# Two graph layers on eight cores: dense memory layout of the partial transfers, an earlier joint epilogue and two attention tiles in the fourth block

**Profiler page.** The page is one execution under the profiler, slowest core; times in us unless marked ns, Lnnn a source line. Parts: engine busy times, 40 slices in busy tenths (PEclk is TensorE's granted clock), DMA queues, the critical chain, the costliest instruction groups (busy, mean ns, idle before and its releaser), DMA issues.

```text
span 1349.7 us, 15870 instructions; the slowest of 8 cores (1338.5 to 1349.7 us)
## 1 busy us (share of the span) xinstructions
PE 1309.1 (97%) x5471; PEld 991.1 (73%) x5471; DVE 1128.3 (84%) x1407; ACT 978.3 (72%) x1156; POOL 102.6 (8%) x136
## 2 busy tenths in 40 slices
PE   6999999999999999999999999999999999999995
PEld 4666767677777777777777777777777777777772
DVE  2776678898988898988888888888888888898986
ACT  4888886877676767676777777777767676767663
POOL 1111110301010101010000001010101010101011
PEclk9999999999999999999999999999999999999998
DMA  8999999999999999999999999999999999999950
GB/s 239 311 326 321 316 305 334 308 328 323 314 312 314 308 325 310 325 319 321 315 328 310 320 317 336 317 337 321 329 326 320 332 317 334 322 336 323 338 194 19
DMA packets 65743, 416.77 MB, mean 309 GB/s; under 512 B 7454, under 2 KB 9600, under 8 KB 19456
## 3 DMA queue, kind: packets, MB, share of 16 engines
q1 hardware_dynamic: 65664, 415.78, 94.4%
HBM read 415.11 MB, written 0.64 MB: 308 GB/s over the span
## 4 chain that ended last, share of the span: by engine, by line
PE 81%; DMA 8%; DVE 4%; ACT 3%; issue 2%; SPq 1%; POOL 0%; ACTq 0%; DVEq 0%
PE bank L537 21%; PE bank L532 21%; PE bank L533 21%; PE bank L584 13%; DMA area_r<-in_adj 8%; PE bank L514 3%; DVE adj_lo L655 2%; ACT adj_hi L957 1%; PE bank L568 1%; PE bank L556 1%; PE bank L496 1%; DVE prob L805 1%; ACT mask_out L964 1%; SPq L415 0%; SPq L391 0%
## 5 line engine op out<-in xcount | busy, mean ns | idle before, releaser
L655 DVE TENSOR_TENSOR adj_lo<-area_r,adj_hi 128x1024 fp32r<-128x1024 f32 x723 | 871.5, 1234 | 179.9 <-ACT adj_hi L957 165.0
L957 ACT CAST adj_hi<-area_r 128x1024 fp32r<-128x1024 f32 (+1 forms) x743 | 752.3, 1033 | 330.1 <-PE bank L537 215.2
L532 PE MATMUL bank<-adj_hi,h_hi 128*128 128x512 f32 (+1 forms) x1465 | 605.6, 414 | 3.2 <-ACT adj_hi L957 3.0
L533 PE MATMUL bank<-adj_hi,h_lo 128*128 128x512 f32 (+1 forms) x1465 | 565.2, 387 | 0.0
L537 PE MATMUL bank<-adj_lo,h_hi 128*128 128x512 f32 (+1 forms) x1465 | 447.5, 388 | 4.2 <-DVE adj_lo L655 3.6
L532 PEld LDWEIGHTS bank<-adj_hi,h_hi 128*128 128x128 f32 x1465 | 276.1, 188 | 73.4 <-issue 14.7
L533 PEld LDWEIGHTS bank<-adj_hi,h_lo 128*128 128x128 f32 x1465 | 276.2, 189 | 64.1 <-issue 13.2
L537 PEld LDWEIGHTS bank<-adj_lo,h_hi 128*128 128x128 f32 x1465 | 271.4, 188 | 67.9 <-DVE adj_lo L655 12.8
L584 PE MATMUL bank<-prob,area_x 128*128 128x512 f32 (+2 forms) x474 | 181.7, 521 | 6.1 <-ACT area_x L1028 3.0
L584 PEld LDWEIGHTS bank<-prob,area_x 128*128 128x128 f32 (+1 forms) x474 | 88.0, 191 | 96.3 <-issue 87.6
L487 POOL TENSOR_TENSOR x_acc<-x_acc,area_x 128x128 f32<-128x128 f32 (+1 forms) x79 | 73.7, 933 | 1059.3 <-ACT area_x L1000 1024.9
(11 more groups left out here) (89 smaller groups left out, 325.0 us busy)
## 6 DMA issues: line engine op xcount, KB each, us to landing
area_r<-in_adj SPq DMA_DIRECT2D x361, 1024.0 KB, 8.3
area_r<-in_adj SPq DMA_DIRECT2D x19, 768.0 KB, 7.5
area_r<-in_adj_narrow SPq DMA_DIRECT2D x19, 544.0 KB, 7.3
area_x<-in_item_t SPq DMA_DIRECT2D x19, 256.0 KB, 8.1
x_t<-in_x_t SPq DMA_DIRECT2D x19, 256.0 KB, 9.0
area_r<-in_adj_narrow SPq DMA_DIRECT2D x1, 408.0 KB, 6.0
out<-area_r SPq DMA_DIRECT2D x1, 320.0 KB
out<-area_r SPq DMA_DIRECT2D x1, 256.0 KB
```

The source lines that it names most:

```text
L532: nc.tensor.matmul(acc, h_hi[:, t, :], mine, start=t == 0 and not whole_steps(g), stop=False)
L533: nc.tensor.matmul(acc, h_lo[:, t, :], mine, start=False, stop=False)
L655: nc.vector.tensor_tensor(low[rows, b, 0:n], raw[rows, g % RAW, lo:lo + n], adj_hi[rows, b, 0:n].bitcast(F32), ALU.subtract).then_inc(lo_m ...
L957: nc.scalar.copy(adj_hi[:, b, 0:n], raw[:, g % RAW, lo:lo + n]).then_inc(hi_made, 1)
```

**Old kernel.**

| what | value |
|---|---|
| median of 3 runs | 1354.8 us (1353.19 to 1355.27) |
| profiled execution: its own time | 1351.59 us |
| its span, slowest core | 1349.7 us (cores 1338.5 to 1349.7) |
| mean granted TensorE clock of the cores | 0.993 to 0.997 of full speed |
| TensorE matmuls busy | 1309.1 us, 97% |
| VectorE busy | 1128.3 us, 84% |
| ScalarE busy | 978.3 us, 72% |
| GpSimd busy | 102.6 us, 8% |
| HBM read | 415.11 MB, 308 GB/s over the span |
| share of TensorE in the chain that ended last | 81% |

**Reference program.**

```python
def layer0(user, item, adj):        # adj is 10000 x 10000, features 128
    h = item @ W_item.T + b_item
    b = user @ W_user.T + b_user
    return relu(adj @ h + b)

def layer1(h, adj):
    Wh = h @ W
    e = leaky_relu(Wh @ a[:128] + (Wh @ a[128:]).T, negative_slope=0.2)
    attention = softmax(where(adj > 0, e, -9e15), axis=1)
    return elu(attention @ Wh)

x = layernorm(x + layer0(x, item_feat, adj))
x = layernorm(x + layer1(x, adj))
```

**Modification.** The last chunk of each block, the parts of the item matrix and the blocks of x become tensors (or leading dimensions) of their own in memory, so that every transfer reads one stretch without gaps. In the fourth block the pieces of the joint epilogue move to earlier chunks, `own_rows` goes from VectorE to ScalarE, the right factors of the first tiles begin at chunk 14 instead of 19, and chunks 15 and 19 take an attention tile each.

```diff
@@ -178,9 +178,9 @@
     slots, b = {}, 0
-    for k in range(FIRST + 1, NB):
-        for c in (1, 5, 9, 13, 17):
-            if b < first_tile(k - 1) or (k, c) == (NB - 1, 17):
+    for k in range(FIRST, NB):
+        for c in (1, 5, 9, 13, 17) if k > FIRST else (15, 19):
+            if k <= FIRST + 1 or b < first_tile(k - 1) or (k, c) == (NB - 1, 17):
                 slots[place(k, c)] = b
@@ -190,12 +190,12 @@
 FIRST_PAIRS = -(-FIRST_TILES // 2)
-RIGHT_SLOTS = {**{place(FIRST, NCH - 1) + 3 * j: j for j in range(FIRST_PAIRS)},
+RIGHT_SLOTS = {**{place(FIRST, 14) + 3 * j: j for j in range(FIRST_PAIRS)},
                **{place(k + 1, 17 + i): 2 * k + i for k in range(FIRST, NB - 1) for i in range(2)}}
...
 
-def two_graph_layers(nc, adj, adj_narrow, item_t, x_t_in, w_item_t, w_user_t, w_att, w_att_t, a_in, b_item, b_user, out):
+def two_graph_layers(nc, adj, adj_last, adj_narrow, adj_narrow_last, item_t, item_last, x_t_in, x_narrow, w_item_t, w_user_t, w_att, w_att_t, a_in, b_item, b_user, out):
     with ExitStack() as ctx:
@@ -243,6 +243,7 @@
         eps_col = sb("eps_col", [P, 1])
+        minus_one = sb("minus_one", [P, 1])
         table_warm = sb("table_warm", [P, 1])
@@ -387,7 +388,10 @@
                 n = steps_of(c) * width_of(k)
-                src = adj_narrow[c, :, 0:n] if k == NARROW else adj[k - (k > NARROW), c, :, 0:n]
+                if c < NCH - 1:
+                    src = adj_narrow[c] if k == NARROW else adj[k - (k > NARROW), c]
+                else:
+                    src = adj_narrow_last if k == NARROW else adj_last[k - (k > NARROW)]
                 sp.dma_start(raw[:, g % RAW, 0:n], src).then_inc(adj_loaded[g % RAW], 16)
@@ -395,13 +399,13 @@
                 n = steps_of(part) * P
-                sp.dma_start(item[:, part % ITEM_RING, 0:n], item_t[:, part * CH * P:part * CH * P + n]).then_inc(item_loaded[part % ITEM_RING], 16)
+                sp.dma_start(item[:, part % ITEM_RING, 0:n], item_t[part] if part < NCH - 1 else item_last).then_inc(item_loaded[part % ITEM_RING], 16)
 
...
                 w = width_of(k)
-                sp.dma_start(x_t[:, k % XT, 0:w], x_t_in[:, column_of(k):column_of(k) + w]).then_inc(x_loaded[k % XT], 16)
+                sp.dma_start(x_t[:, k % XT, 0:w], x_narrow if k == NARROW else x_t_in[k - (k > NARROW)]).then_inc(x_loaded[k % XT], 16)
 
@@ -434,6 +438,7 @@
             nc.gpsimd.memset(ident, 0.0).then_inc(constants_made, 1)
+            nc.gpsimd.memset(minus_one[:, :], -1.0)
             nc.gpsimd.memset(eps_col[:, :], LN_EPS).then_inc(constants_made, 1)
@@ -601,11 +606,11 @@
                     user_term(k)
-                if k == FIRST and 4 <= c < 4 + FIRST:
-                    z_rows(c - 4)
+                if k == FIRST and 2 <= c < 2 + FIRST:
+                    z_rows(c - 2)
                 if k > FIRST and c == 4:
                     z_rows(k - 1)
-                if k == FIRST and c == 16:
+                if k == FIRST and c == 11:
                     spread_scores()
@@ -761,11 +766,6 @@
                                         ts[:, 0:OWN, 1:2].to_broadcast([P, OWN, P]), ALU.mult).then_inc(s_diag_made, 1)
-
-            def own_rows():
-                dve.wait_ge(rows_made, FIRST)
-
-                nc.vector.tensor_scalar(x1_own[:, :, :], x1[:, 0:OWN, :], -1.0, None, ALU.add).then_inc(own_copied, 1)
 
@@ -836,19 +836,17 @@
                 if k == FIRST:
-                    if 3 <= c < 3 + FIRST:
-                        residual(c - 3)
-                    if 7 <= c < 7 + FIRST:
-                        row_stats(c - 7)
+                    if 1 <= c < 1 + FIRST:
+                        residual(c - 1)
+                    if 4 <= c < 4 + FIRST:
+                        row_stats(c - 4)
+                    if c == 8:
+                        scores(0)
+                    if c == 9:
+                        own_scores()
                     if c == 12:
-                        scores(0)
+                        ab_columns(0)
                     if c == 13:
-                        own_scores()
-                    if c == 16:
-                        own_rows()
-                    if c == 17:
-                        ab_columns(0)
-                    if c == 18:
                         cap_scores()
@@ -1011,6 +1009,11 @@
 
+            def own_rows():
+                act.wait_ge(rows_made, FIRST)
+
+                nc.scalar.activation(x1_own[:, :, :], x1[:, 0:OWN, :], ACT.Identity, bias=minus_one[:, 0:1]).then_inc(own_copied, 1)
+
             def own_factors():
@@ -1041,16 +1044,17 @@
                 if k == FIRST:
-                    if c == 2:
-                        for first in range(FIRST):
-                            relu(first)
+                    if c < FIRST:
+                        relu(c)
+                    if c == 7:
+                        deviation(0)
+                    if 8 <= c < 8 + FIRST:
+                        rows(c - 8)
                     if c == 11:
-                        deviation(0)
-                    if 13 <= c < 13 + FIRST:
-                        rows(c - 13)
-                    if c == 15:
                         columns(0)
-                    if c == NCH - 1:
+                    if c == 12:
+                        own_rows()
+                    if c == 14:
                         own_factors()
@@ -1131,16 +1135,24 @@
         whole = np.concatenate([by_chunk[..., 0:at_narrow], by_chunk[..., after:]], axis=-1).reshape(NCH, CH, P, NB - 1, IB)
+        tiles = np.ascontiguousarray(whole.transpose(3, 0, 2, 1, 4))
+        narrow = np.ascontiguousarray(by_chunk[..., at_narrow:after].transpose(0, 2, 1, 3))
+        x_t = x[columns].T
+        x_whole = np.concatenate([x_t[:, 0:at_narrow], x_t[:, after:]], axis=1)
         item_t = np.zeros((D, STEPS * P), np.float32)
...
 
-            "adj": np.ascontiguousarray(whole.transpose(3, 0, 2, 1, 4)).reshape(NB - 1, NCH, P, CH * IB),
-            "adj_narrow": np.ascontiguousarray(by_chunk[..., at_narrow:after].transpose(0, 2, 1, 3)).reshape(NCH, P, CH * LAST_W),
-            "item_t": item_t,
-            "x_t": np.ascontiguousarray(x[columns].T),
+            "adj": np.ascontiguousarray(tiles[:, 0:NCH - 1]).reshape(NB - 1, NCH - 1, P, CH * IB),
+            "adj_last": np.ascontiguousarray(tiles[:, NCH - 1, :, 0:LAST_STEPS]).reshape(NB - 1, P, LAST_STEPS * IB),
+            "adj_narrow": np.ascontiguousarray(narrow[0:NCH - 1]).reshape(NCH - 1, P, CH * LAST_W),
+            "adj_narrow_last": np.ascontiguousarray(narrow[NCH - 1, :, 0:LAST_STEPS]).reshape(P, LAST_STEPS * LAST_W),
+            "item_t": np.ascontiguousarray(item_t[:, 0:(NCH - 1) * CH * P].reshape(D, NCH - 1, CH * P).transpose(1, 0, 2)),
+            "item_last": np.ascontiguousarray(item_t[:, (NCH - 1) * CH * P:]),
+            "x_t": np.ascontiguousarray(x_whole.reshape(D, NB - 1, IB).transpose(1, 0, 2)),
+            "x_narrow": np.ascontiguousarray(x_t[:, at_narrow:after]),
             "w_item_t": np.ascontiguousarray(w_item.T),
```

**Effect.** The kernel now needs 0.67% less time.

| | before | after |
|---|---|---|
| median | 1354.8 us (1353.19 to 1355.27) | 1345.2 us (1344.82 to 1346.52) |
| ratio | | 0.9933, 95% interval 0.9921 to 0.9944 |
| profiled execution: its own time | 1351.59 us | 1344.95 us |
| its span, slowest core | 1349.7 us | 1343.2 us |

The change is worth 9.6 us. The profiled execution of before was 1.6 us faster than the fastest timed one, so the two traces hold 6.6 us of it; 3 us lie in executions that left no trace. On another chip the same two kernels took 1348.04 and 1341.78 us, 6.3 us apart (last experiment).

The account below looks back on a forecast made before the run. The prediction took transfers to bound the first 200 us and the fourth block, and TensorE the stretch from about 290 us. Sum: 1354.8 - 4.2 (two blocks) + 1.5 (fourth block) - 1 (layout) = about 1351 us, range 1346.0 to 1355.5.

Parts of the forecast that it names:

- Two attention tiles leave stretches that TensorE sets: Tenth and eleventh blocks, or their neighbours: four attention tiles instead of five, 2 x 2.1 = 4.2 us less.
- The fourth block has 7 us of room: Fourth block, set by transfers: denser epilogue and two added tiles cost 1 to 2 us in ScalarE and VectorE stalls.
- The layout is worth 1 us at most: First 200 us, set by transfers: the memory layout, altering no size or packet count that matters, gains 1 us at most.
- From 290 us on TensorE sets the pace: From about 290 us: TensorE never stands still, matrix work sets the pace, and transfers can go at least 4% faster.
- The tail and the start: Tail from 1300 us: stays as it was. First 200 us: transfers set them, and the layout gains 1 us at most.
- The other side: Packed epilogue delays splits, raw buffers come free late, transfers lose 6 us instead of 2: 1357 us; chance of slower 0.07.

Follow-up runs that it names:

- last experiment: The whole change run again, no edit, against the kernel before on a third chip (1348.04 us): 1341.78 us, ratio 0.9951 (0.9938 to 0.9965).

**Why the prediction was wrong: the direction was right, the layout was priced at a quarter.**

The forecast was 1351.0 us (1346.0 to 1355.5) from 1354.8; measured were 1345.2 us. The gain has two causes. The memory layout alone (last chunks, item parts and x blocks each in one stretch) took 4.1 us off, and the schedule alone (two attention tiles moved into the fourth block, an earlier epilogue there) 3.2 us, both on a second chip where the kernel before took 1349.1 us. The forecast gave them 1 and 2.7, so the layout is the main cause of the miss. A third chip showed 6.3 us for the whole change; why the first one showed 9.6 is open.

The kernel works through 20 blocks of 20 chunks of 1 MB, each chunk loaded into one of four raw buffers; an attention tile is a piece of second-layer matrix work put between two chunks.

- **Two attention tiles leave stretches that TensorE sets, for 4.2 us.** Right in place and size: the tenth and eleventh blocks together went from 131.9 to 127.7 us. The schedule alone took 3.2 us off (ratio 0.9976, 0.9967 to 0.9984).
- **The fourth block has 7 us of room and loses only 1 to 2 us.** It lost 2.5 us. With the new schedule but the old layout it took 68.4 us, 1.4 to 1.7 more than with the old schedule (67.0 and 66.7), as forecast; with the new layout it took 67.0 us without the two tiles and 69.3 with them, so more than half of their 4.2 us is paid again there. The room was there in the sum only; that it comes in pieces between late chunks, too short for a tile of 2.1 us, is how I read it, and no run shows it. The sum was off by about 1 us here, in the other direction than the whole.
- **The layout is worth 1 us at most, at the start, since it alters no size and no packet count.** This is the step that failed. With the layout alone the kernel took 4.1 us less (0.9969, 0.9956 to 0.9981); with the last chunks alone 2.5 us less (0.9985, 0.9976 to 0.9994). Bytes and packets did stay the same. The duration of a packet changed: 6144 B from 352 to 275 ns in the mean, 2048 B of x from 140 to 104 ns. The Trainium skill, Perfetto Trace Analysis, section Contiguity and DMAs, says that contiguity only matters within a partition's line of SBUF. By that rule the layout would have been worth nothing, and it was worth 4.1 us: the SBUF side was the same in both kernels, with rows of 2 to 6 KB, and only the arrangement in HBM was altered. Whether it is the gap between rows or the place of the array that counts is open: with the gaps kept in arrays of their own the last chunks took 6.9 us to land, between the 6.2 to 6.6 without gaps and the 7.5 of before. The Trainium skill, DMA: Bandwidth & Descriptors, section Latency and other measured facts, tells of slower copies for row pitches at large powers of two, from 512 KiB on, and advises tiles laid out contiguously; the pitches here were 8 KiB for most last chunks and about 40 KB for item and x, so no run here shows its case, but its advice paid.
- **From 290 us on TensorE sets the pace, and the transfers can go 4% faster.** Half right, and what hid the gain. The claim came from means over 100 and 200 us. A block with four attention tiles has them at chunks 1, 5, 9 and 13 (counted from 0); then eight chunks pass until the next one. There TensorE takes a chunk of 1048576 B each 2.72 us, which is 385 GB/s, while the transfers gave 310 to 335 in such windows. At these rates the lead in the four raw buffers would shrink by 0.4 to 0.7 us a chunk; measured from landing to first use it fell from 1.5 us at the last chunk of a block to 0.5 and 0.1 at the next two (old layout, new schedule), and from 2.1 to 1.0 and 0.4 with the new layout. On the slower cores it ran out: the chunk came late, VectorE weighed the next tile late, TensorE waited up to 1.2 us before its matmuls, and the worst of these blocks took 64.7 to 65.8 us instead of 63.8. Busy time hardly shows it: TensorE read as 199.39 of 200 us busy. The Trainium skill, Perfetto Trace Analysis, section Identifying the Most-Contended Engine, calls matmul busy time no good measure of nearness to the roofline; the trace agrees that it cannot be relied on, since blocks 13 to 19 became 2.2 us shorter and the busy time read nearly 100% in both kernels. With the new schedule and the old layout TensorE's waits for these tiles were there (2.1 us in the mean of the cores, 3.5 on core 1), with the layout alone they came to 0.15 and 0.9 us. As the slowest core sets the time, a core that stalled counts in full if it is that one.
- **The tail and the start.** The tail stayed (36.6 and 36.5 us). Block 3 ended 1.9 us earlier on the first chip and 2.0 to 3.2 us earlier between old and new item and x layout on the second; 0.8 to 1.8 us of that is that TensorE's first matmul waits for the first item part, which now lands sooner. So the start alone gained more than the 1 us forecast for the whole layout.
- **The other side: 1357 us if the packed epilogue holds up the splits and the transfers lose 6 us.** This was not seen: the fourth block took 67.0 us with the packed epilogue and without the two tiles, and 66.7 to 67.4 us with the old epilogue.

The sum with measured sizes is -1.9 (start) + 2.5 (fourth block) - 4.2 (tenth and eleventh) - 2.2 (13 to 19) - 0.4 (the last) + 0.2 (all else) = -6.0 us on the mean of the cores, and the profiled executions differ by 6.6. The other 3 us of the 9.6 are in executions of the kernel before that no trace shows; since the difference was 6.3 us on another chip, where the kernel before is itself faster by 6.8 us, stalls of the old layout that vary by chip are a guess that no run tests.

**What to carry to other kernels.**

Where a transfer reads rows with gaps, lay its source out as one stretch in an array of its own even if packets and bytes stay the same: it cost nothing here and gave 4.1 of 1349 us. Judge a prefetch by the hungriest run of chunks and the depth of its buffers, not by the mean rate, and look for its failure at the first optional piece of work behind that run. Measure stages by the distance between fixed instructions, for every core, before believing a full busy column; and price work that is moved into "room" at what the gaps can really take in, here under half (two tiles of 4.2 us lengthened the block by 2.3).

**What the runs showed of the hardware.**

- Packets of the same size took different times by how the source lay in HBM: 6144 B in 352 to 366 ns (rows 8192 B apart), 328 ns (the same gaps in an array of their own) and 275 to 297 ns (dense); 2048 B in 140 to 144 ns (rows about 40 KB apart) and 102 to 106 ns (dense). Their medians did not move (234 and 84 ns, before and after): it is the slow share that shrank.
- The same kernel took 1354.8, 1349.1 and 1348.0 us on three chips, at the same granted clock of 0.99 and more. The whole change was 0.9933 (0.9921 to 0.9944) on the slowest of them and 0.9951 (0.9938 to 0.9965) on another, with intervals that overlap. The tenth and eleventh blocks together took 131.9 us with five tiles each on both chips where that was traced, and 127.7 or 127.8 us with four on all three.
- On single cores the granted clock fell from 2.4 to 1.2 GHz for a few us in the middle of full work. Before, core 1 had such a fall at 409 us, after 14.00 of 14 us busy, and its seventh block took 67.9 us; core 3 had none there and took 66.3. The two cores from 409 to 413 us, columns as in the windows above (clock behind POOL's busy time):

```profile
409.00:413.00 4.00, 4.00 (x12) 3.15 (x12) 2.52 (x4) 1.05 (x1) 0.00 (x0) 0.57 1.02 311
...
409.00:413.00 4.00, 4.00 (x19) 3.30 (x18) 3.39 (x4) 3.14 (x4) 0.00 (x0) 1.00 0.96 365
```

  In these 4 us core 1 did 12 matmuls and core 3 did 19, and the two blocks differ by 1.6 us. Such falls are part of why equal cores differ in span, and the kernels before and after both have them.
